# Attention: the DMAs that stack q and k are grouped by part and moved to other slots

**Trace summary.** How to read it: one execution, slowest core, us unless ns; L and a number is a source line. 1 busy time by engine, 2 the same in 40 slices (tenths; PEclk the granted TensorE clock), 3 DMA queues, 4 the chain that set the end, 5 groups by cost and what they waited for, 6 DMA issues and landing times. The chain is left out here.

```text
span 2536.5 us, 49339 instructions
## 1 busy us (share of the span) xinstructions
PE 2071.8 (82%) x16104; PEld 1446.5 (57%) x16104; DVE 1543.6 (61%) x4196; ACT 1417.9 (56%) x2765; POOL 1142.0 (45%) x1594
## 2 busy tenths in 40 slices
PE   4658999305999999999999999999999787799960
PEld 3546777203666666656666666666666566577740
DVE  7756557434566666666666666666666387555641
ACT  4646666203666666656666666666566365556640
POOL 0775007764443444345444434443443057600576
PEclk9879999755999999999999999999899798899985
DMA  5366889417877787788778778877777013588962
GB/s 136 129 195 216 245 235 276 124 43 182 225 214 221 225 236 214 220 223 228 217 221 231 220 210 234 233 221 218 217 225 223 18 39 101 185 244 236 272 201 78
DMA packets 382770, 496.56 MB, mean 196 GB/s; under 512 B 43956, under 2 KB 316212, under 8 KB 382516
## 3 DMA queue, kind: packets, MB, share of 16 engines
q1 hardware_dynamic: 326644, 308.21, 45.2%
q0 software_dynamic: 53248, 184.07, 22.2%
q10 hardware_dynamic: 2624, 1.13, 0.3%
HBM read 252.56 MB, written 214.95 MB: 184 GB/s over the span
## 5 line engine op out<-in xcount | busy, mean ns | idle before, releaser
L1358 DVE CUSTOM_DVE_ANT_0 at_junk<-at_ps_s,at_rel 128x512 bf16<-128x512 f32 x1024 | 664.9, 687 | 283.1 <-PE at_ps_s L959 242.2
L1132 ACT ACTIVATE at_probs<-at_ps_t 128x512 f32<-128x512 f32 x1024 | 559.8, 597 | 113.1 <-PE at_ps_t L944 98.1
L1141 ACT COPY at_src<-at_ps_r 128x512 f32<-128x512 f32 x512 | 301.4, 589 | 423.6 <-PE at_ps_r L971 378.7
L944 PE MATMUL at_ps_t<-tab_ident,at_rel 128*128 128x128 f32 x3328 | 504.8, 293 | 0.0
L517 POOL DMA_INDIRECT ffn_zg<-rows_z,rows_home x256 | 256.7, 1003 | 376.7 <-issue 373.3
L944 PEld LDWEIGHTS at_ps_t<-tab_ident,at_rel 128*128 128x128 f32 x3328 | 378.7, 148 | 72.4 <-issue 9.4
L959 PE MATMUL at_ps_s<-at_ks,at_qs 24*128 24x512 f32 x1024 | 317.2, 519 | 33.3 <-DVE at_mx L1358 27.6
L507 POOL DMA_INDIRECT rows_x<-ffn_xe,rows_index x256 | 260.4, 1017 | 184.7 <-ACT ffn_xe L459 106.2
L985 PE MATMUL at_ps_v<-at_probs,at_v 128*32 128x256 f32 x4096 | 339.9, 405 | 0.2 <-ACT at_probs L1132 0.2
L1206 POOL COPY at_far<-at_src 128x4 f32<-128x4 f32 x256 | 48.2, 188 | 615.4 <-ACT at_src L1141 615.4
L718 DVE TENSOR_TENSOR ffn_h<-ffn_silu,ffn_ps_gate 128x512 f32<-128x512 f32 x248 | 170.2, 686 | 254.4 <-ACT ffn_silu L480 253.9
(11 more groups left out here) (196 smaller groups left out, 3298.0 us busy)
## 6 DMA issues: line engine op xcount, KB each, us to landing
at_band<-at_src POOLq DMA_DIRECT2D x256, 574.0 KB, 4.8
at_rel<-at_band SPq DMA_DIRECT2D x512, 143.5 KB, 3.7
ffn_w_expert<-rows_w SPq DMA_DIRECT2D x92, 768.0 KB, 4.9
ffn_xg<-rows_x SPq DMA_DIRECT2D x92, 256.0 KB, 3.6
rows_z<-ffn_y SPq DMA_DIRECT2D x92, 256.0 KB, 5.3
rows_x<-ffn_zero SPq DMA_DIRECT2D x46, 256.0 KB
at_rel<-at_band SPq DMA_DIRECT2D x64, 128.0 KB, 3.3
at_rel<-at_band SPq DMA_DIRECT2D x64, 127.5 KB, 3.2
```

The lines of the kernel that those rows point to most:

```text
L944: ins = pe.matmul(ps_t[:, i, HALF * n + P * l:HALF * n + P * (l + 1)], rel[:, c % RREL, l, 2 * hp + i, kb * P:(kb + 1) * P], ident[:], sta ...
L1132: act.activation(probs[:, kp, 2 * hp + i].rearrange("p n q -> p (n q)"), ps_t[:, i, :], ACT.Exp).then_inc(exp_done.sem, 1)
L1141: act.copy(src[:, l, 2 * hp:2 * hp + 2, 0:BAND], ps_r[:, :, 0:BAND]).then_inc(qr_out.sem, 1)
L1358: dve.tensor_tensor_reduce(out=junk[:, i, :], in0=ps_s[:, i, :], in1=rel[:, c % RREL, l, h, :], scale=1.0, scalar=-3e38, op0=ALU.add, op1= ...
```

**Timings so far.**

- median of three runs: 2537.7 us
- profiled execution: 2538.32 us, span 2536.5 us
- TensorE busy: 2071.8 us (82%)
- VectorE busy: 1543.6 us (61%)
- ScalarE busy: 1417.9 us (56%)
- GpSimd busy: 1142.0 us (45%)
- mean granted TensorE clock: 0.90 of full speed
- DMA queue of SyncE and ScalarE (q1): 45.2% of 16 engines' span

**Computes.**

```python
q, k, v = proj(Wq, bq), proj(Wk, bk), proj(Wv, bv)           # b h s 8
dist = clip(arange(s)[:, None] - arange(s)[None, :], -128, 128) + 128
scores = einsum('bhqd,bhkd->bhqk', q, k)
scores = scores + einsum('bhqd,qkd->bhqk', q, rel_emb[dist])  # the relative term
attn = softmax(scores / sqrt(8), axis=-1)
local_ctx = einsum('bhqk,bhkd->bhqd', attn, v)
sigma_q = elu(q) + 1.0
global_attn = (sigma_q @ M) / (sigma_q @ z + 1e-06)
out = (gate * local_ctx + (1.0 - gate) * global_attn) @ Wo.T + bo
```

**Patch.** QUERIES_IN and KEYS_IN now name a slot, a half of it and a part. `spread` issues the four DMAs (one for each head of a set) of one part instead of four of a mixed sequence of heads and parts. For q both high parts are issued in the first half of slot 1, behind a wait for q_hi alone, and the low part in the first half of slot 2. Before, the three groups of four were in slot 2 (both halves) and slot 3 (first half), all behind q_lo. For k the first group stays in a first half and the others follow: high parts in slot 3 (both halves) and the low part in the first half of slot 4, where before they were in slot 3 (second half) and slot 4 (both halves). In every slot the order on SyncE is: first fetch, row of maxima, first half of the stacking, second fetch, second half. In the first sequence ScalarE issues one high part of q and one of k, behind the waits for q_hi and k_hi.

```diff
--- before.py
+++ after.py
@@ -783,8 +783,8 @@
     PROJECT_Q, Q_OUT, Q_HIGH = (0, 3), (1, 0), (1, 1)
     PROJECT_K, K_OUT, K_HIGH = (1, 2), (1, 3), (2, 0)
     PROJECT_V, V_OUT = (2, 2), (2, 3)
-    QUERIES_IN = ((2, 0), (2, 1), (3, 0))
-    KEYS_IN = ((3, 1), (4, 0), (4, 1))
+    QUERIES_IN = (((1, 0), 0), ((1, 0), 1), ((2, 0), 2))
+    KEYS_IN = (((3, 0), 0), ((3, 1), 2), ((4, 0), 1))
 
     with ExitStack() as ctx:
         def sb(name, shape, dt=F32):
@@ -903,11 +903,10 @@
 
             return slice(P * (2 * half_of(c) + l), P * (2 * half_of(c) + l + 1))
 
-        def spread(eng, b, n, parts, to, rings):
+        def spread(eng, b, a, parts, to, rings):
 
             r = b % R2
-            for m in range(HG * n, HG * n + HG):
-                h, a = divmod(m, PART)
+            for h in range(HG):
                 at = 32 * h + HD * a
                 eng.dma_start(to[at:at + HD, r].bitcast(F32), parts[a][32 * h:32 * h + 32, :].bitcast(F32)).then_inc(rings[r].sem, 16)
 
@@ -1154,13 +1153,13 @@
                     klo_done.wait(act, b, 0)
                     act.activation(k32[:], misc[:], ACT.Identity, bias=bk[:, 0:1]).then_inc(k32_done.sem, 1)
                 elif b == 0 and place == (2, 1):
-                    act.wait_ge(qlo_done.sem, qlo_done.at(b, 1))
+                    act.wait_ge(qhi_done.sem, qhi_done.at(b, 1))
                     act.wait_ge(cleared.sem, 3)
                     spread(act, b, 1, (q_hi, q_hi, q_lo), qs, q_in)
                 elif b == 0 and place == (3, 0):
-                    act.wait_ge(klo_done.sem, klo_done.at(b, 1))
+                    act.wait_ge(khi_done.sem, khi_done.at(b, 1))
                     act.wait_ge(cleared.sem, 4)
-                    spread(act, b, 1, (k_hi, k_lo, k_hi), ks, k_in)
+                    spread(act, b, 2, (k_hi, k_lo, k_hi), ks, k_in)
                 elif place == (4, 1):
                     act.wait_ge(neg_done.sem, neg_done.at(b, 1))
                     r = 1 - par_of(c)
@@ -1303,19 +1302,21 @@
             def stack(c, half):
 
                 b, place = coming(c), (c % PER, half)
-                if place in QUERIES_IN:
-                    n = QUERIES_IN.index(place)
-                    if n == 0:
-                        sp.wait_ge(qlo_done.sem, qlo_done.at(b, 1))
-                        t_done.wait(sp, c - c % PER, 0)
-                    if b > 0 or n != 1:
-                        spread(sp, b, n, (q_hi, q_hi, q_lo), qs, q_in)
-                elif place in KEYS_IN:
-                    n = KEYS_IN.index(place)
-                    if n == 0:
-                        sp.wait_ge(klo_done.sem, klo_done.at(b, 1))
-                    if b > 0 or n != 1:
-                        spread(sp, b, n, (k_hi, k_lo, k_hi), ks, k_in)
+                for at, a in QUERIES_IN:
+                    if at == place and (b > 0 or a != 1):
+                        if a == 0:
+                            sp.wait_ge(qhi_done.sem, qhi_done.at(b, 1))
+                            t_done.wait(sp, c - c % PER, 0)
+                        elif a == 2:
+                            sp.wait_ge(qlo_done.sem, qlo_done.at(b, 1))
+                        spread(sp, b, a, (q_hi, q_hi, q_lo), qs, q_in)
+                for at, a in KEYS_IN:
+                    if at == place and (b > 0 or a != 2):
+                        if a == 0:
+                            sp.wait_ge(khi_done.sem, khi_done.at(b, 1))
+                        elif a == 1:
+                            sp.wait_ge(klo_done.sem, klo_done.at(b, 1))
+                        spread(sp, b, a, (k_hi, k_lo, k_hi), ks, k_in)
 
             def slot(c):
                 if item(c + 3) is not None:
```

**Effect.** The edit cost 1.6% of the run time.

The changed kernel takes 2574.18 us (median of 9 runs, 2568.06 to 2585.43) against 2536.19 us of the kernel before beside it (10 runs). The ratio is 1.0157, 95% interval 1.0136 to 1.0178: 38 us slower, where 2508 us and a gain were forecast. The profiled execution has a span of 2565.4 us.

The account below looks back on a forecast made before the run. In attention, TensorE was taken to stop once per sequence for the last stacked q, its DMAs late on SyncE's in-order queue. Sum: 2537.7 - 36 (wait gone) + 6 (new fetch wait) = 2508 us, range 2488 to 2533.

Parts of the forecast that it names:

- The price of the wait for q: Attention: TensorE's band product waits 2.4 us a sequence for q's last stacked piece; removing it saves 15 x 2.4 = 36 us.
- The issue times: SyncE queue, slot 1: eight stacking issues add 5.8 us ahead of a fetch, which is issued from 1422.4 to 1424.3.
- the slip passed on: SyncE queue: about 4.2 us were idle, so only 1.6 us of lateness pass on.
- the landing of the delayed fetch: Relative-term fetch lands 3.7 us after last issue, about 1427.5; VectorE waits 0 to 1 us, say 0.4: 6 us back.
- The way to the other side that the prediction named: Fetch behind eight stacks lands 3 to 4 us late, stopping VectorE: 52 us against 36, about 2554 us; slower 0.07.
- the new places of k: Stacking of k: keys end a half slot earlier, which saves nothing by itself.

**Why the prediction was wrong.**

**The main cause.** The eight copies of q's high parts into the stack stand in slot 1 (of the eight slots of a sequence) ahead of the second fetch of the relative term (the part of the scores that is read back from the band in DRAM, and which VectorE adds before it takes the row maxima), on SyncE's in-order queue. The fetch is issued 7 us later than before and lands behind the bytes of these copies, VectorE stops for it for 3.1 us in every sequence, and the rest of SyncE's list slips too. With the stacking of q alone changed the kernel took 2565.1 us. With the same DMAs in the same order by part, but in one group of four for each half slot, all behind that fetch (second half of slot 1, both halves of slot 2), it took 2510.5 us. These two kernels differ in nothing but the three places, and 55 us lie between them. A part of these comes through the clock: TensorE runs 11.2 us a sequence at 1.2 GHz in the one and 7.1 in the other.

**The price of the wait for q was nearly right.** The step said that TensorE waits 2.4 us a sequence for the last piece of q, and that 15 x 2.4 = 36 us can be had. The wait was gone in the changed kernel, and the interval between rows of maxima that ends in slot 4 fell from 11.9 to 10.0 us. With the groups moved half a slot earlier in the kernel before and nothing else, the time was 2507.1 us against 2538.2, a gain of 31 us. Not all of it is the wait itself: TensorE also ran 3.0 us a sequence less at 1.2 GHz there (6.3 against 9.3), which is worth at most half of that, 1.5 us a sequence or 22 us in 15. How much of the 31 us came that way is not shown, and this share was not in the step.

**The issue times were near, the slip passed on was not.** Eight issues were put at 5.8 us and took 6.08; the fetch was to be issued about 6.8 us after the row of maxima of slot 1 and came 7.2 us after it (1442.65 to 1449.81), 7.7 on average. Only 1.6 us of lateness were to reach the list of slot 2, as 4.2 us of the queue were taken to be idle. Its first fetch was issued 2.9 us later than before, on average over 14 sequences.

**The step that failed is the landing of the delayed fetch.** It was taken to land 3.7 us after its last issue, the median of the page, which left VectorE 0 to 1 us of waiting, say 0.4. In the sequence shown the last of the four was issued at 1451.66 and landed at 1457.62: 5.96 us, and 5.7 on average over 14 sequences. Even in the kernel before, the last of these four takes 4.4 us. VectorE waited 3.12 us there, and 3.1 us on average: 15 x 3.1 = 46 us where the sum had 6. The last piece of the fetch was there 3.4 us later than the step had it: 2.0 from the landing, and 1.4 from a later issue. The way to the other side that the prediction named (a fetch 3 to 4 us late, about 2554 us) was this one, and it was held for unlikely.

**The wait cost more than its length.** With 46 us in place of 6 the sum would be 2548 us, and the kernel took 2574. Two terms were put at nothing. The clock: in 10 of 14 sequences TensorE's granted clock fell to 1.2 GHz after VectorE's wait, during which TensorE had stood idle as well, and the slot that holds the wait took 14.6 us, against 12.7 in the other four and 10.4 before. Over the whole sequence the time at 1.2 GHz rose by 1.4 us only, worth at most 11 us in 15 sequences. And the new places of k: with k as before the time was 9 us less. How the 26 us split between the two, and what else is in them, is not shown.

**Why the landing took longer: the bytes ahead of it.** The windows of 2 us show what changed (us, busy time of TensorE, its weight loads, VectorE, ScalarE and GpSimd, granted clock, DMA share, GB/s). The kernel before, with the end of a store of the band and most of the fetch of slot 1:

```profile
1419.00:1421.00 2.00, 2.00 (x26) 1.38 (x24) 1.31 (x4) 1.40 (x3) 0.42 (x2) 1.00 1.02 282
```

The changed kernel at the same point of slot 1, with the stacks there instead:

```profile
1446.00:1448.00 2.00, 2.00 (x24) 1.30 (x24) 1.31 (x4) 1.48 (x3) 0.42 (x2) 1.00 0.53 94
```

TensorE, VectorE, ScalarE and GpSimd do nearly the same in both rows. The DMA engines move 282 GB/s in the one and 94 in the other. The delayed fetch then goes out with the next one, eight in 6.08 us, while the last packets of the stacks and a store of 574 KB are still under way. What lengthens its landing is told by the kernel with 1/32 of the bytes in the eight copies: there the fetch is issued as late (7.6 us behind the row of maxima, 7.7 in the changed kernel) and beside a store as well, and it lands in 4.1 us, no longer than the 4.4 before. So the bytes of the stacks lengthen the landing, the late issue by itself does not. VectorE still waits 1.2 us for this fetch there: that much of the 3.1 is the later issue. Stores land late as well, in 7.5 us on average in this slot where they took 4.9, and they are waited for: ScalarE's wait for the store went from 1.9 to 6.7 us a sequence.

**It is neither the issue time alone nor the bytes alone.** With 1/32 of the bytes in the eight DMAs and the same issue time the kernel took 2550.2 us; with all bytes but behind the fetch it took 2556.8; with four ahead and four behind it took 2552.4. Each gives back 17 to 24 us of the 38. In the latter two the row of maxima and the first fetch of slot 2 were late instead, TensorE waited for the row in slot 3 and had 4.5 to 4.8 us a sequence at 1.2 GHz in the next slot (1.1 in the kernel before). The whole gain came with four in each half slot behind the fetch. These kernels with the whole gain also had k in its old places, and the three others did not, so k's share is in that difference.

**The order by part is not the main cause**, though the packets made it look so. By part, the four DMAs of a group write rows that differ by multiples of 32, and a 2 KB packet takes 164 ns on average. With the mixed order (four DMAs in turn through heads and parts) in the same places it takes 140 ns and the kernel takes 2575.6 us, no less than the changed one's 2574.2; but there the eight start 1.5 us later, which can hide a gain. The pair of kernels with q half a slot earlier in either order starts its copies at nearly the same time: 2510.5 us by part and 2507.1 mixed, and the intervals of their ratios overlap. The Trainium skill (SBUF — State Buffer, "Door 1: The DMA port swizzle") says that 32 partitions further on is the same DMA port and 64 further on the other port of the cluster. By that rule 8 rows reach 2 of 16 ports, and a group by part keeps to the same two of each half. The packet times agree with it; no run shows the time of the kernel to depend on it.

**What stays open.** How the new places of k cost their share: with k as before, the changed kernel was 9 us faster by the medians (2565.1 to 2574.2). The interval into slot 5 is 11.5 to 11.8 us in the four kernels with k in its old places and 12.7 to 14.1 in six of the seven with each group of k half a slot earlier, so that the last one is in the first half of slot 4 and not in the second (11.8 in the one with four ahead of the fetch and four behind it), but with k as before the changed kernel loses as much in the two slots after it. The run with k alone changed (2593.9 us) put eight DMAs in a row in slot 3 and measures that too. It was also not tried whether the 14 us of the kernel with four ahead and four behind are due to the four ahead, to the empty second half of slot 2 or to k, nor what the falls of the clock cost by themselves.

**What to carry to other kernels.**

A queue that is issued in order is a timetable. Before moving a group of DMAs ahead of another transfer, count the bytes that will then be under way in front of it, and do not take its landing time from the median of the page: here it went from 4.4 to 5.7 us. Look at the last transfer of a group, as that is the one waited for, and at what the clock does after a wait. When a late input costs a wait, try first to shift its groups by the smallest step that keeps the pattern of the queue: half a slot brought 31 us here, where a whole slot with eight in one lump cost 38.

**What the hardware showed beside that.**

A stacking DMA of 64 KB from 32 rows to 8 rows holds the SyncE queue for 0.72 us and a fetch of 143.5 KB from DRAM for about 0.45 (1.80 for four, without a wait between them). The first does not get cheaper with fewer bytes: eight took 5.88 us with 1/32 of them and 6.08 with all.

The stacks nearly alone kept the DMA engines at a share of 0.53. The Trainium skill (DMA: Bandwidth & Descriptors, "Why a DMA increments its semaphore by 16 and not by 1") says that a DMA runs on the largest number of engines up to 16 that divides the slowest dimension of both sides. By that rule a DMA with 32 rows on one side and 8 on the other uses 8 of 16 engines, and the share of 0.53 agrees with it.
